# A weight quantiser that reads each matrix once, in a fused SSM mixer and ternary FFN layer

**Profiler page.** The page is one execution under the profiler, slowest core; times in us unless marked ns, Lnnn a source line. Parts: engine busy times, 40 slices in busy tenths (PEclk is TensorE's granted clock), DMA queues, the critical chain, the costliest instruction groups (busy, mean ns, idle before and its releaser), DMA issues.

```text
span 1819.0 us, 22110 instructions
## 1 busy us (share of the span) xinstructions
PE 1645.7 (90%) x8268; PEld 853.6 (47%) x8268; DVE 1256.7 (69%) x2033; ACT 701.8 (39%) x1119; POOL 609.5 (34%) x547
## 2 busy tenths in 40 slices
PE   4468879998999999999899989999999998999898
PEld 2234434545444544455444544445544554455443
DVE  5787796776767677577757777576775777666544
ACT  5733443334433354333533344333533335333322
POOL 2145510464023720265004640247103560056400
PEclk9768789999999999999999999999999999989999
DMA  5144420001000010001000010000100000000000
GB/s 198 64 157 157 155 82 1 1 24 41 7 1 12 18 41 1 1 18 45 9 1 6 24 35 7 1 16 15 41 1 1 18 24 7 1 1 24 12 1 23
DMA packets 26826, 58.65 MB, mean 32 GB/s; under 512 B 5728, under 2 KB 6240, under 8 KB 24672
## 3 DMA queue, kind: packets, MB, share of 16 engines
q1 hardware_dynamic: 26720, 57.24, 9.3%
HBM read 48.85 MB, written 8.39 MB: 31 GB/s over the span
## 4 chain that ended last, share of the span: by engine, by line
PE 45%; DVE 27%; issue 9%; ACT 8%; POOL 6%; DVEq 0%; POOLq 0%; ACTq 0%
PE psF L616 21%; PE psM L464 8%; PE psF L625 7%; DVE work L890 4%; DVE work L835 3%; POOL S L1292 2%; PE psF L597 2%; DVE work L923 2%; ACT work L1161 2%; DVE work L881 2%; PE psF L550 2%; DVE work L928 1%; PE psM L597 1%; DVE st L943 1%; PE psM L586 1%
## 5 line engine op out<-in xcount | busy, mean ns | idle before, releaser
L1263 POOL TENSOR_TENSOR work<-a,tri_le 128x1024 f16<-128x1024 f16 x128 | 258.5, 2043 | 592.1 <-PE psM L513 534.6
L616 PE MATMUL psF<-x1T,Wup 128*128 128x512 f16 x1024 | 244.2, 382 | 13.9 <-DVE work L972 12.5
L616 PE MATMUL psF<-x1T,Wgate 128*128 128x512 f16 x1024 | 243.3, 381 | 0.0
L464 PE MATMUL psM<-uTs,Win 128*128 128x512 f16 x960 | 226.5, 390 | 7.1 <-DVE Win L719 2.6
L625 PE MATMUL psF<-Wdown,hid 128*128 128x512 fp8e4 x1024 | 229.1, 379 | 0.4 <-DVE hid L982 0.4
L464 PE MATMUL psM<-Win,uTs 128*128 128x512 f16 (+1 forms) x1152 | 206.8, 330 | 3.5 <-DVE work L923 3.5
L982 DVE TENSOR_TENSOR hid<-work,hid 128x512 f16<-128x512 f32 x128 | 111.1, 868 | 138.3 <-ACT hid L1194 138.3
L835 DVE SCALAR_TENSOR_TENSOR work<-work,cw 128x512 f32<-128x512 f32 x240 | 179.8, 749 | 5.7
L1203 ACT ACTIVATE work<-psF,wsc 128x512 f32<-128x512 f32 x128 | 87.3, 687 | 215.7 <-PE psF L616 205.9
L616 PEld LDWEIGHTS psF<-x1T,Wup 128*128 128x128 fp8e4 x1024 | 100.1, 99 | 129.7 <-DVE work L972 15.9
L616 PEld LDWEIGHTS psF<-x1T,Wgate 128*128 128x128 fp8e4 x1024 | 100.7, 98 | 122.4 <-issue 2.9
(11 more groups left out here) (168 smaller groups left out, 2322.2 us busy)
## 6 DMA issues: line engine op xcount, KB each, us to landing
uTf<-in_uT SPq DMA_DIRECT2D x8, 1024.0 KB, 5.6
hid<-in_W_upT SPq DMA_DIRECT2D x8, 1024.0 KB, 4.8
res<-in_u SPq DMA_DIRECT2D x32, 256.0 KB, 2.7
hid<-in_W_gateT SPq DMA_DIRECT2D x8, 1024.0 KB, 4.8
hid<-in_W_downT SPq DMA_DIRECT2D x8, 1024.0 KB, 5.3
out_y<-x SPq DMA_DIRECT2D x32, 256.0 KB, 2.0
hid<-in_W_inT SPq DMA_DIRECT2D x4, 512.0 KB, 8.5
work<-in_W_inT SPq DMA_DIRECT2D x1, 2048.0 KB, 13.6
```

The lines of the kernel that those rows point to most:

```text
L464: i = mm(bank, w if channels_out else x, x if channels_out else w, start=(kd == 0 and wi == ui), stop=(kd == KD - 1 and wi == 1))
L616: ins = mm(bank[:, :], Wm[:, kd, e * P:(e + 1) * P], x1T[:, i, kd, :], start=(kd == 0 and i == 0), stop=(kd == KD - 1 and i == 1))
L1263: i = g.tensor_tensor(am[:, 2 * grp + part, :].rearrange("p (h i) -> p h i", h=HG), av.unsqueeze(2).broadcast_to([P, HG, P]), tri_le16[:, ...
```

**Starting point.**

| what | value |
|---|---|
| time, median of 3 | 1818.47 us (1818.41 to 1818.76) |
| the profiled execution | 1820.22 us, its span 1819.0 us |
| busy over the span: TensorE, VectorE, ScalarE, GpSimd | 90%, 69%, 39%, 34% |
| read from HBM, written | 48.85 MB, 8.39 MB |
| TensorE busy in 25 us, from 50, 75, 100, 125, 150, 175, 200, 225, 250 us | 17.0, 4.0, 21.8, 18.6, 22.4, 14.1, 24.8, 19.2, 19.2 |
| VectorE busy in the same stretches | 19.2, 16.2, 24.1, 20.0, 19.0, 21.1, 16.7, 23.8, 22.0 |
| share of the transfer engines in the same stretches | 0.22, 0.38, 0.39, 0.44, 0.29, 0.41, 0.63, 0.42, 0.04 |
| TensorE busy from 300 to 500 us | 190 of 200 us |
| GpSimd's eight products by the norm weights | 21.67 to 30.87 us |
| VectorE takes up the first result of the first FFN | 273.25 us |

**Reference program.**

```python
def ternary_quant(w):
    scale = jnp.mean(jnp.abs(w)) + EPS
    q = jnp.clip(jnp.round(w / scale), -1.0, 1.0) * scale
    return w + jax.lax.stop_gradient(q - w)
...
zxbcdt = u @ W_in.T                       # z 1024, x 1024, B 128, C 128, dt 16
xBC = silu(causal_conv4(xBC) + conv_b)
dt = softplus(dt + dt_bias)
...                                       # chunked state-space scan over 64-token chunks, 16 heads
yg = y * silu(z)
yg = yg * rsqrt(mean(yg * yg) + EPS)
mixed = (yg * norm_w) @ W_out.T           # 1024 -> 512
x = layernorm(x + mixed)
...
wu, wg, wd = ternary_quant(W_up), ternary_quant(W_gate), ternary_quant(W_down)   # 2048 x 512 each
x = layernorm(x + (silu(x @ wu.T) * (x @ wg.T)) @ wd.T)
```

**Patch.** Two more staging places (`fst`, 16 KB in each partition) stand beside the two in `hid`. All four pieces of a matrix are held from the sum to the quantising. ScalarE's absolute values go to the fp8 matrix's place, which is overwritten later, and the staged values stay. The first matrix's first two pieces are loaded at the start, ahead of the output weights, behind the z part of the input weights. The first five `ffw` steps move beside the last steps of the first mixer; the others follow in the same order, six beside `outw`, sixteen in the chunks. GpSimd's products by the norm weights move from the setup to a step in the first mixer. The numbering of the sums follows the plan, the matmul that spreads a sum comes one step earlier, a scratch row of `dts` is shared, and `dynamic_dma_scratch_size=512` is set.

```diff
-        dts = sb("dts", [P, 10, NC * H])
+        dts = sb("dts", [P, 9, NC * H])
+        fst = sb("fst", [P, 2, DE])
...
-        w_stage = hid32.rearrange("p (s n) -> p s n", s=2)
+        w_stage = [fst[:, 0, :], fst[:, 1, :], hid32[:, 0:DE], hid32[:, DE:2 * DE]]
...
-        PLAN += interleave(mixer(0)[XT + 1:], inw[16:])
+        PLAN += interleave(mixer(0)[XT + 1:], inw[16:], ffw[:5])
         PLAN += masks(0)
-        PLAN += interleave(outw, ffw[:6])
-        PLAN += phase2(0, [], mixer(1)[:EARLY], ffw[6:])
+        PLAN += interleave(outw, ffw[5:11])
+        PLAN += phase2(0, [], mixer(1)[:EARLY], ffw[11:])
...
# TensorE
             def ffw(m, i):
-                if i == W_PIECES + 1:
-                    weight_sum(3 + m)
+                if i == W_PIECES:
+                    weight_sum(("ffn", m))
...
# VectorE
-                    n = 2 * W_PIECES * m + i - 1
-                    s, width = n % 2, w_stage.shape[2]
-                    dst = mats[m][:, (i - W_PIECES - 1) * width:(i - W_PIECES) * width]
-                    ve.wait_ge(sem[f"ffn_in{s}"], 16 * (n // 2 + 1))
-                    ve.wait_ge(sem["abs_out"], XH)
-                    then(v.tensor_scalar(dst, w_stage[:, s, :], lower, None, ALU.is_lt, saturate=False))
-                    v.scalar_tensor_tensor(dst, w_stage[:, s, :], upper, dst, ALU.is_gt, ALU.subtract,
+                    j = i - W_PIECES - 1
+                    dst = mats[m][:, j * DE:(j + 1) * DE]
+                    ve.wait_ge(sem[f"ffn_in{j}"], 16 * (m + 1))
+                    if m == 2:
+                        ve.wait_ge(sem["abs_out"], XH)
+                    then(v.tensor_scalar(dst, w_stage[j], lower, None, ALU.is_lt, saturate=False))
+                    v.scalar_tensor_tensor(dst, w_stage[j], upper, dst, ALU.is_gt, ALU.subtract,
                                            saturate=False).then_inc(sem["ffn_q"], 1)
...
# ScalarE
-                    act(w_stage[:, s, :], w_stage[:, s, :], ACT.Abs,
+                    se.wait_ge(sem[f"ffn_in{i}"], 16 * (m + 1))
+                    if m == 2:
+                        se.wait_ge(sem["abs_out"], XH)
+                    act(mats[m][:, i * DE:(i + 1) * DE], w_stage[i], ACT.Abs, saturate=False,
                         accum_out=sums[:, m * W_PIECES + i:m * W_PIECES + i + 1]).then_inc(sem["abs_ffn"], 1)
...
# GpSimd: the loop moves from setup() to a step of the input weights
-                for x in range(XT):
-                    row = stageO[x // XH][:, x % XH, :]
...
+            def inw(i):
+                if i == N_IN + 1:
+                    for x in range(XT):
+                        row = stageO[x // XH][:, x % XH, :]
...
# loads
+                load(z_stage, W_in_v[:, :, 0:DI]).then_inc(sem["z_in"], 16)
+                load_ffn(0, 0)
+                load_ffn(0, 1)
                 rows = W_outT.rearrange("(i x p) d -> i p x d", p=P, x=XH)
                 for i in range(2):
                     load(stageO[i], rows[i]).then_inc(sem[f"wout_in{i}"], 16)
-                load(z_stage, W_in_v[:, :, 0:DI]).then_inc(sem["z_in"], 16)
                 load_uT(1)
...
-            def load_ffn(n):
...
+            def load_ffn(m, j):
...
+                if m:
+                    sy.wait_ge(sem["ffn_q"], W_PIECES * (m - 1) + j + 1)
+                elif j >= 2:
                     sy.wait_ge(sem["win_lo"], N_IN)
...
             def ffw(m, i):
-                n = 2 * W_PIECES * m + i - (i > W_PIECES)
-                if n == 0:
-                    load_ffn(0)
-                    load_ffn(1)
-                if i != W_PIECES and n + 2 < 6 * W_PIECES:
-                    load_ffn(n + 2)
+                if (m, i) in ((0, 0), (0, 1)):
+                    load_ffn(0, 2 + i)
+                if i > W_PIECES and m < 2:
+                    load_ffn(m + 1, i - W_PIECES - 1)
```

More of the change, by code:

```diff
@@ L187, in build @@
         psF = [ctx.enter_context(nc.psum_tensor(f"psF{i}", [P, T], F32)) for i in range(4)]
-        names = """uT_in small_in bc_in z_in x_in0 x_in1 x_in2 x_in3 wout_in0 wout_in1 ffn_in0 ffn_in1
+        names = """uT_in small_in bc_in z_in x_in0 x_in1 x_in2 x_in3 wout_in0 wout_in1 ffn_in0 ffn_in1 ffn_in2 ffn_in3
             res_in0 res_in1 stored0 stored1 stored2 stored3
@@ L215, in build @@
         turned = [0] + list(range(2, CT))
+        mats = [Wup[:, :, :].rearrange("p k n -> p (k n)"), Wgate[:, :, :].rearrange("p k n -> p (k n)"),
+                Wdown[:, :, :].rearrange("p k n -> p (k n)")]
         def heads(v, n):
@@ L376, in build @@
         }
+        sums_at = {("setup",): "x", ("inw", N_IN + 4): "z", ("outw", 3): "out",
+                   **{("ffw", m, W_PIECES): ("ffn", m) for m in range(3)}}
+        sum_of = {key: n for n, key in enumerate(sums_at[step] for step in PLAN if step in sums_at)}
         holders = {id(psM): [], id(psF): []}
@@ L392, in build @@
                 hold(psM, "umax", 0)
-                hold(psM, "wsum", 0)
+                hold(psM, "wsum", sum_of["x"])
             elif what == "u_scale":
@@ L398, in build @@
                 if a[0] == N_IN + 4:
-                    hold(psM, "wsum", 1)
+                    hold(psM, "wsum", sum_of["z"])
             elif what == "outw":
                 if a[0] == 3:
-                    hold(psM, "wsum", 2)
+                    hold(psM, "wsum", sum_of["out"])
             elif what == "ffw":
-                if a[1] == W_PIECES + 1:
-                    hold(psM, "wsum", 3 + a[0])
+                if a[1] == W_PIECES:
+                    hold(psM, "wsum", sum_of["ffn", a[0]])
             elif what == "mix":
@@ L476, in u_scale, with weight_sum @@
                     to_all("umax", t, 0, "u_spread", "umax_full")
-            def weight_sum(n):
-                to_all("wsum", n, 1, "w_spread", "wsum_full")
+            def weight_sum(key):
+                to_all("wsum", sum_of[key], 1, "w_spread", "wsum_full")
             def setup():
                 u_scale(0, 1)
-                weight_sum(0)
+                weight_sum("x")
             def inw(i):
                 if i == N_IN + 4:
-                    weight_sum(1)
+                    weight_sum("z")
             def outw(i):
                 if i == 3:
-                    weight_sum(2)
+                    weight_sum("out")
             def ffw(m, i):
-                if i == W_PIECES + 1:
-                    weight_sum(3 + m)
+                if i == W_PIECES:
+                    weight_sum(("ffn", m))
             def mix(t, n):
@@ L707, in setup @@
                 ve.wait_ge(sem["abs_x"], KD + 1)
-                sum_scale(abs_x, W_TOP, IN_INV, 0, 0, "x_scale")
+                sum_scale(abs_x, W_TOP, IN_INV, 0, sum_of["x"], "x_scale")
                 ve.wait_ge(sem["small_in"], 16 * 6)
@@ L727, in inw @@
                     ve.wait_ge(sem["abs_z"], KD)
-                    sum_scale(abs_z, W_TOP, Z_INV, 4, 1, "z_scale")
+                    sum_scale(abs_z, W_TOP, Z_INV, 4, sum_of["z"], "z_scale")
                 if 1 <= i <= N_Z:
@@ L735, in outw @@
                     ve.wait_ge(sem["abs_out"], XH)
-                    sum_scale(abs_out, W_TOP * NORM_GAIN, OUT_INV, 2, 2, None)
+                    sum_scale(abs_out, W_TOP * NORM_GAIN, OUT_INV, 2, sum_of["out"], None)
                     v.tensor_scalar(tmp[2], tmp[2], 1.0 / NORM_GAIN, None, ALU.mult).then_inc(sem["out_scale"], 1)
@@ L743, in outw @@
                     v.scalar_tensor_tensor(lo, src, tmp[2], hi, ALU.mult, ALU.subtract).then_inc(sem["wout_lo"], 1)
-            mats = [Wup[:, :, :].rearrange("p k n -> p (k n)"), Wgate[:, :, :].rearrange("p k n -> p (k n)"),
-                    Wdown[:, :, :].rearrange("p k n -> p (k n)")]
             def ffw(m, i):
@@ L752, in ffw @@
                     then(v.tensor_reduce(sum3[:, m:m + 1], sums[:, m * W_PIECES:(m + 1) * W_PIECES], AX.X, ALU.add))
-                    spread_w(3 + m, sum3[:, m:m + 1])
+                    spread_w(sum_of["ffn", m], sum3[:, m:m + 1])
                 elif i > W_PIECES:
                     if i == W_PIECES + 1:
-                        collect_w(3 + m, mean, ALU.add)
+                        collect_w(sum_of["ffn", m], mean, ALU.add)
                         then(v.tensor_scalar(mean, mean, 1.0 / (DE * D), QUANT_EPS, ALU.mult, ALU.add))
@@ L778, in scale_z @@
                 v.tensor_scalar(half, uall, Z_INV, 0.5 / U_TOP, ALU.mult, ALU.mult).then_inc(sem["half"], 1)
-            raw, low, e, s2, q2, pl, dt, a, dldt, s_ = (dts[:, i, :] for i in range(10))
+            raw, low, e, s_, q2, pl, dt, a, dldt = (dts[:, i, :] for i in range(9))
             def by_chunk(x):
@@ L1079, in ffw @@
                 if i < W_PIECES:
-                    n = 2 * W_PIECES * m + i
-                    s = n % 2
-                    se.wait_ge(sem[f"ffn_in{s}"], 16 * (n // 2 + 1))
-                    act(w_stage[:, s, :], w_stage[:, s, :], ACT.Abs,
+                    se.wait_ge(sem[f"ffn_in{i}"], 16 * (m + 1))
+                    if m == 2:
```

(39 more changed lines are left out.)

**After the run.** New time over old: 1.0091, so slower.

| what | value |
|---|---|
| time after, median of 5 | 1835.43 us (1833.08 to 1837.65) |
| time before, median of 5 in the same comparison | 1818.47 us (1815.72 to 1820.25) |
| ratio after / before | 1.0091, 95% interval 1.0077 to 1.0105 |
| the profiled execution after | 1833.12 us, its span 1831.9 us |
| read from HBM | 36.26 MB (before 48.85 MB) |

The kernel became 17 us slower, though it reads 12.6 MB less. The loss is made before the first FFN. VectorE takes up the first FFN result 16.3 us later, and from there the two profiled executions run 1542.4 us (after) and 1545.7 us (before), so nothing is lost later.

A forecast was written before the change was run, and what follows sets the result against it. VectorE was taken to set the pace until about 275 us, TensorE nearly full after. Terms -10.8 + 3 + 2.4 = -5.4 us, with one or two more from a shorter chain, gave 1812 us, range 1803 to 1818.5.

The forecast's parts named there:

- 10.8 us of better filled idle time: Stages before the first FFN: quantisings placed anew, -14.5, +11 - 3, -3.6, +1.3 and -2 us, together -10.8 us.
- 5.4 us of new costs: Last chunk and first mixer: +3 us for exposed waits, +2.4 us net for GpSimd's moved products.
- a little more: Loads and sums before the first FFN: a shorter chain may take off another one or two us.
- only what ends earlier in the first 275 us can change the time: Whole kernel: TensorE is nearly full from 275 us on, so only earlier ends before that shorten the span.
- the second read costs little: Matrix loads: reading the matrices a second time costs little, as the transfer engines have room.
- VectorE sets the pace: Up to 275 us: VectorE is busy most of every stretch from 100 us, TensorE 14 to 25 of each 25 us.
- idle time filled by the moved quantisings: Output-weight stage and chunks 1, 2: idle time takes 3 of 11 us, two quantisings for +1.3 us, and 2 us of wait.
- The wait of 5.6 us in chunk 1: Chunk 1: of VectorE's 5.6 us wait behind ScalarE, 2 us were counted as gone.
- The last chunk without fillers: Last chunk: four quantisings leave, -14.5 us, as VectorE has almost no idle time; exposed waits for ScalarE and GpSimd, +3 us.
- The other way that the prediction named: Quantisings before the first gate push chunks back 11 us or more, last chunk chain-bound: near 1823 us; slower overall 0.11.
- The products by the norm weights: First mixer: first convolution about 2 us earlier, VectorE loses about 4.6 us beside GpSimd's 9.2 us of products; net +2.4 us.

**Why the prediction was wrong.**

It was forecast that the kernel would become faster, 1812 us, by 10.8 us of better filled idle time less 5.4 us of new costs, and a little more. It took 1835.43 us, 17.0 us more than the 1818.47 us before. The main cause is the new order of the steps: it filled, on balance, no idle time, laid waits bare in the last chunk, and moved work beside GpSimd, where it is stretched. With the order put back, in a kernel whose spreading matmul (the tiny one that spreads a matrix's sum over the partitions) was already back, the time fell from 1831.37 to 1821.72 us, by 9.65 us. The spreading matmul moved one step ahead costs 4.1 us (put back alone: 1831.37 us), and GpSimd's products by the norm weights, moved beside a full VectorE, cost 3.3 us (put back alone: 1832.08 us). With all three put back, the one read of the matrices alone took 1818.42 us, a ratio of 0.9998 (0.9989 to 1.0008). The three parts, 4.1 + 9.65 + 3.3, make the 17 us.

**What bounds the stage.** That only what ends earlier in the first 275 us can change the time was right: VectorE takes up the first FFN result 16.3 us later, and the rest of the execution is not longer. That the second read costs little was right too: without it, nothing measurable changes. That VectorE sets the pace there was right only in part. TensorE is the busier one in two of the stretches (22.4 against 19.0 of 25 us from 150 us, 24.8 against 16.7 from 200 us), and the order in which the engines wait for each other counted as much as VectorE's work.

**The step that failed: idle time filled by the moved quantisings.** The prediction took 3 us off beside the output weights, 6 us off in chunk 2 and 2 us in chunk 1. Against 3.63 us for each quantising gained or lost, these stages came out at +1.6, -0.2 and +0.3 us: on balance, none of the 11 us. Idle time of VectorE there is no free room. Each wait is a link of a chain through ScalarE and TensorE, and VectorE works in its program's order, so a quantising ahead of the link that the others wait for delays them too. Beside the output weights three quantisings stand ahead of the output scale, and ScalarE stood idle for 14.04 us until the scale came. VectorE's idle time did fall there, by 3.6 us, but the rest of its work grew by 5.1 us, as later steps fell beside GpSimd's products: two remainders of the output weights took 5.75 us instead of 2.47 us. And it was the early sums that lowered the idle time: in kernels whose spreading matmul and products are back, it was 8.0 us with the old order, 5.4 us with the early sums and one quantising there, and 5.5 us with four quantisings. The forecast also placed the quantisings in the wrong chunks (it gave none of them to chunk 1, where four stand now and none stood, and two more to chunk 2, which lost two). Since each costs about the same in these chunks, that cancels in the sum.

**The wait of 5.6 us in chunk 1.** Two of it were forecast to go. In the changed kernel 3.6 us of it are gone, as a quantising now ends right ahead of it. But the second gate product of the chunk, which had waited for nothing, now waits 3.89 us, and the chunk became 14.8 us longer for four quantisings of 14.5 us. The loads have no part in it: with one read and everything else as before, ScalarE waits for no load in the chunks any more, and this wait still measures 5.58 us.

**The last chunk without fillers.** That quantisings would leave it, and that about 3 us of waits would then show, had the mechanism right. Two left it, not four, and it became 3.5 us shorter instead of 7.3 us: 3.8 us came back, for half of the work taken out. It was read as a stretch in which VectorE has almost no idle time; the quantisings in it were covering waits. The order alone costs 5.3 us there, the largest part of the 7.6 us by which it moves the first FFN result. With four quantisings in it again the kernel took 1822.67 us, about 5 us less than the 1828 us that the single effects leave for the same kernel without them, and VectorE's waits of 4.1, 2.9 and 1.8 us for TensorE and ScalarE vanished.

**The other way that the prediction named.** It put the slower outcome at 1823 us: quantisings ahead of the first gate that push the chunks back without filling idle time, and a last chunk bound by its chain. Both came about. The time was 12 us above it, 4.1 us of that from the spreading matmul, which it did not count.

**The products by the norm weights.** Forecast +2.4 us: about 2.2 us back from the earlier halo, 4.6 us lost beside GpSimd. Measured: 2.5 us back, about 6 us lost, 3.3 us in the time. The mechanism was right, and the doubling seen in one row (1.52 us against 0.75 us) held for the large instructions: three taps 4.49 us against 2.32 us. Two sizes were off. GpSimd is slowed too, so its eight products took 10.4 us, not 9.2 us; and two copies of three columns beside them took 1.01 and 0.96 us instead of 0.16 and 0.17 us. The Trainium skill, "SBUF — State Buffer", section "Who interferes with whom", states that a VectorE instruction with two inputs in SBUF contends with a GpSimd instruction that reads SBUF, and one with at most one such input outside the two-port modes does not. The trace agrees on the first: the taps doubled. It agrees on the second for a gate product with one input in PSUM, which took 0.67 us at 219.54 us with GpSimd busy from 217.23 to 221.17 us, and 0.69 us elsewhere. The copies, and the first operation of a quantising (2.78 us instead of 1.28 us), read one tile of SBUF and were stretched; no row tells whether they ran in a two-port mode.

**What the prediction did not see.** The move of the spreading matmul by one step has no term in it. TensorE reached it before VectorE had written its input, stood still for 5.07 us, and the next gate product stood behind it: VectorE got a second wait of 5.72 us in chunk 0. With the matmul put back alone, that wait was gone and the first FFN result came 6.7 us earlier. The Trainium skill, "PSUM — Partial Sum Buffer", section "Engine vs sequencer instructions", says that matmuls start and complete in program order. The trace agrees: the twelve matmuls of the gate product, which need nothing of the spread sum, start 0.6 us after the spreading matmul.

**Left open.** Of the 6.7 us that the spreading matmul costs up to the first FFN, the time shows 4.1 us; of the order, the time shows 9.65 us and the first FFN 7.6 us. From that point the profiled executions of the kernels run between 1542 and 1547 us, without a difference in the program behind it, and why is open, so single differences below 3 us are better read at the first FFN result than in the whole time. How the order's cost splits is read from profiles of single executions: +5.3 us in the last chunk, +2.5 us beside the output weights, +1.2 us in the first mixer, -1.7 us in chunk 1. Only the last chunk's part has a run of its own, and the kernel that it is compared with has an inferred time. The spreading matmul's 4.1 us and the order's 9.65 us were measured one after the other, the matmul under the new order and the order with the matmul back; the early matmul under the old order was not run.

**What to carry to other kernels.**

Before work is moved into an engine's idle time, ask what that idle time waits for. Work that stands ahead of an instruction on which the other engines wait pushes that instruction back, and the wait comes again further on: here 5.58 us became 2.00 and 3.89 us. Ask as well which waits the work covers where it stands now. Here 7.3 us of work taken out of the last chunk gave back 3.5 us.

A tiny matmul on a TensorE that works in order needs its input by the time TensorE gets there. Put it behind the independent matmuls, not ahead of them. Here one step made 4.1 us.

An engine that is off the critical path is not free beside a full VectorE: look at what GpSimd's two-input products will overlap. Here eight of them moved cost 3.3 us.

**What the runs showed of the hardware.**

- Beside GpSimd's products, VectorE's instructions with two tiles in SBUF took 1.6 to 2.3 times as long (3.86 us against 2.35 us; 4.49 us against 2.32 us; 5.75 us against 2.47 us), and copies of three columns six times (1.01 us against 0.16 us). The slowed one is now GpSimd, now VectorE: of two GpSimd products of the same shape, the first took 3.94 us beside the second half of a quantising (3.86 us instead of 2.35 us). The next took 1.90 us, as without company, and VectorE's first half of a quantising beside it took 2.78 us instead of 1.28 us (timelines of GpSimd and VectorE after):

```profile
217.23 3.94 POOL L1282 TENSOR_TENSOR work<-xtok,dts 128x1024 f32<-128x1024 f32 x1
221.13 1.90 POOL L1288 TENSOR_TENSOR work<-xtok,dskip 128x1024 f32<-128x1024 f32 x1
...
215.55 3.86 DVE L770 SCALAR_TENSOR_TENSOR Wdown<-fst,wsc,Wdown 128x2048 fp8e4<-128x2048 f32 x1
...
221.33 2.78 DVE L769 TENSOR_SCALAR Wdown<-fst,wsc 128x2048 fp8e4<-128x2048 f32 x1
```

- This stall of TensorE cost twice. After its idle time of 5.07 us the twelve matmuls of the gate product took 4.32 us; in the kernel with the spreading matmul put back alone, which has no stall there, the same twelve took 2.75 us. The granted clock was 1.00 (the level of 2.4 GHz) in the last 1.1 us ahead of the stall, 0.50 (the level of 1.2 GHz) from 146 to 149 us behind it, and 1.00 throughout the twelve in the kernel without it. Over 125 to 150 us it was 0.57 with the stall and 0.74 without, as the two rows of the stretch show (TensorE, its weight loads, VectorE, ScalarE, GpSimd busy; granted clock; share of the transfer engines; GB/s), after first:

```profile
125.00:150.00 25.00, 18.29 (x67) 11.79 (x66) 14.89 (x21) 9.71 (x15) 8.18 (x6) 0.57 0.00 1
```

```profile
125.00:150.00 25.00, 22.57 (x99) 14.29 (x100) 18.82 (x30) 11.10 (x17) 8.19 (x6) 0.74 0.00 1
```
